# The first graph's adjacency: who copies its turned chunks, and when the later four are turned

## The diff under test

The first pair of products now comes after the turning of chunks 0 to 3 alone. Chunks 4 and 5 are turned between the two pairs of step 0, chunks 6 and 7 between step 0 and step 1; after the latter TensorE waits until ScalarE has copied all four. ScalarE copies chunks 1 and 3, VectorE chunks 0 and 2, and ScalarE does so before it makes the first high parts. Its copies of chunks 4 to 7 come after the high parts of steps 0 and 1.

```diff
@@ flip (TensorE)
                     if HC <= c < HC + 2:
-                        pe.wait_ge(adj_turned, c - 1)
+                        pe.wait_ge(adj_turned, HC)
@@ flip_late (TensorE)
                     if (s, u) == (0, 1):
+                        flip(HC)
+                        flip(HC + 1)
+                    if (s, u) == (1, 0):
                         flip(C - 2)
                         flip(C - 1)
-                    if (s, u) == (1, 0):
                         pe.wait_ge(late_turned, HC)
 
                 pe.wait_ge(const_ready, 3)
-                for c in range(C - 2):
+                for c in range(HC):
                     flip(c)
                 run_of(0, 0, flip_late)
@@ ScalarE
-                for j, c in ((0, HC), (1, HC + 2)):
+
+                for c in (1, 3):
+                    act.wait_ge(adj_flipped, c + 1)
+                    act.activation(adjT[:, :, c * P:(c + 1) * P], flipped(c), ACT.Copy).then_inc(adj_turned, 1)
+                for j in range(2):
                     prepare(0, j, 0)
                     prepare(0, j, 1)
+                for c in range(HC, C):
                     take_flipped(c)
-                    take_flipped(c + 1)
                 prepare(0, 2, 0)
@@ VectorE
-                for c in range(HC):
+                for c in (0, 2):
                     dve.wait_ge(adj_flipped, c + 1)
                     dve.tensor_copy(adjT[:, :, c * P:(c + 1) * P], flipped(c)).then_inc(adj_turned, 1)
```

## What the kernel has to compute

```python
scores = x.mean(axis=1) @ router_w + router_b
top1 = jnp.argmax(scores, axis=-1)
W = expert_w[top1]
support = jnp.einsum('bnh,bhk->bnk', x, W)
out = jnp.einsum('bnm,bmk->bnk', adj, support)
...
y = (out - m) * inv * bn_gamma[top1][:, None, :] + bn_beta[top1][:, None, :]
x = _layernorm(x + jax.nn.relu(y), axis=-1)
```

## Where the time went without the edit

| | before |
|---|---|
| median of 3 executions | 2896.55 us (2896.07 to 2898.09) |
| the profiled execution's own time | 2896.99 us |
| its span in the trace | 2895.3 us |
| TensorE (matmul) busy | 2658.2 us, 92% |
| VectorE busy | 2521.3 us, 87% |
| ScalarE busy | 1663.9 us, 57% |
| TensorE's share of the chain that ended last | 85% |
| busy in 0 to 17 us: TensorE, VectorE, ScalarE | 9.19, 8.47, 5.90 us |
| busy in 17 to 30 us: TensorE, VectorE, ScalarE | 13.00, 10.49, 7.17 us |

### Profiler output for the unedited kernel

How to read it: one execution, slowest core, us unless ns; L and a number is a source line. 1 busy time by engine, 2 the same in 40 slices (tenths; PEclk the granted TensorE clock), 3 DMA queues, 4 the chain that set the end, 5 groups by cost and what they waited for, 6 DMA issues and landing times.

```text
span 2895.3 us, 37120 instructions
## 1 busy us (share of the span) xinstructions
PE 2658.2 (92%) x11843; PEld 2220.2 (77%) x11843; DVE 2521.3 (87%) x2819; ACT 1663.9 (57%) x1825; POOL 201.8 (7%) x283
## 2 busy tenths in 40 slices
PE   8999999999999999999999999999999999554444
PEld 7888888888888888888888888888888887444433
DVE  8998989797989898989898898989797988997777
ACT  5455555555455646465646455555545465887766
POOL 1000000000000000000000000000000001111111
PEclk9999999999999999999999999999999999676666
DMA  6645455554555454545454545445454434999999
GB/s 197 160 143 127 150 116 167 116 174 116 150 132 152 123 147 136 130 139 129 150 118 152 124 144 123 152 116 174 116 174 113 134 146 177 389 427 427 427 426 394
DMA packets 192333, 528.97 MB, mean 183 GB/s; under 512 B 15986, under 2 KB 77618, under 8 KB 160562
## 3 DMA queue, kind: packets, MB, share of 16 engines
q1 hardware_dynamic: 156898, 341.46, 35.3%
q0 software_dynamic: 18432, 67.12, 12.5%
q10 hardware_dynamic: 16976, 120.07, 10.0%
HBM read 398.56 MB, written 130.02 MB: 183 GB/s over the span
## 4 chain that ended last, share of the span: by engine, by line
PE 85%; SPq 6%; ACT 4%; DVE 2%; DMA 2%; issue 1%; ACTq 0%; POOL 0%; DVEq 0%; POOLq 0%
PE acc L430 84%; SPq L318 4%; SPq L315 2%; ACT x_piece L700 2%; DMA out_piece<-outT_scratch 1%; DVE x_piece L1068 1%; DVE ln_stats L1071 1%; ACT out_piece L679 1%; ACT out L679 1%; ACT zT L679 0%; DMA adj_first<-in_adj 0%; ACTq L253 0%; PE acc L509 0%; PE acc L474 0%; DVE ln_mv L1076 0%
## 5 line engine op out<-in xcount | busy, mean ns | idle before, releaser
L430 PE MATMUL acc<-t_hi,s_hi 128*128 128x512 f32 x3584 | 1394.8, 389 | 0.0
L430 PE MATMUL acc<-t_hi,s_lo 128*128 128x512 f32 x3584 | 1394.2, 389 | 0.0
L430 PE MATMUL acc<-t_lo,s_hi 128*128 128x512 f32 x3584 | 1394.2, 389 | 0.0
L430 PEld LDWEIGHTS acc<-t_hi,s_hi 128*128 128x128 f32 x3584 | 672.8, 188 | 140.0 <-issue 0.2
L430 PEld LDWEIGHTS acc<-t_lo,s_hi 128*128 128x128 f32 x3584 | 672.8, 188 | 139.5
L430 PEld LDWEIGHTS acc<-t_hi,s_lo 128*128 128x128 f32 x3584 | 672.7, 188 | 139.7
L800 DVE TENSOR_TENSOR s_lo<-l,s_hi 128x1024 fp32r<-128x1024 f32 x384 | 467.8, 1218 | 235.3 <-ACT s_hi L555 234.2
L555 ACT ACTIVATE s_hi<-l 128x1024 fp32r<-128x1024 f32 x384 | 404.5, 1053 | 333.6 <-PE acc L430 322.2
L574 ACT ACTIVATE t_hi<-zT 128x1024 fp32r<-128x1024 f32 x192 | 201.4, 1049 | 121.2 <-DVE zT L763 121.2
L747 DVE STREAM_TRANSPOSE adjT<-adj_raw 128x1024 f32<-128x1024 f32 x120 | 258.1, 2151 | 0.0
L574 ACT ACTIVATE t_hi<-adjT 128x1024 fp32r<-128x1024 f32 x192 | 201.7, 1051 | 87.2 <-DVE adjT L763 86.3
(11 more groups left out here) (112 smaller groups left out, 1922.8 us busy)
## 6 DMA issues: line engine op xcount, KB each, us to landing
out<-in_x POOLq DMA_DIRECT2D x128, 512.0 KB, 5.4
l<-in_L_gnn_expert_w SPq DMA_DIRECT2D x64, 1024.0 KB, 5.4
x_piece<-in_x SPq DMA_DIRECT2D x64, 1024.0 KB, 34.7
l<-in_x SPq DMA_DIRECT2D x63, 1024.0 KB, 6.0
adj_raw<-in_adj SPq DMA_DIRECT2D x480, 128.0 KB, 4.1
outT_scratch<-out ACTq DMA_DIRECT2D x60, 1024.0 KB, 4.9
out_y<-x_piece ACTq DMA_DIRECT2D x52, 1024.0 KB, 9.7
zT<-outT_scratch SPq DMA_DIRECT2D x20, 1024.0 KB, 35.1
```

The lines of the kernel that those rows point to most:

```text
L430: last = pe.matmul(acc[bank_set][:, i, :], st[q][:, t, rows], mv[q][:, t, :], start=(first and t == 0 and n == 0), stop=(close and t == 1 ...
```

## Expected

TensorE was taken to bound this part, so a shift of its start comes out whole at the end. Wait +1.1, turning +1.9 and start -1.1 made about +2 us; forecast 2898.8 us (+0.08%), between 2896.2 and 2901.4.

## Timing with the edit

Change in run time: +0.13%.

| | before | after |
|---|---|---|
| median of 22 executions each | 2896.64 us (2895.70 to 2899.42) | 2901.06 us (2899.24 to 2902.95) |
| the profiled execution's own time | 2896.99 us | 2901.19 us |
| its span | 2895.3 us | 2899.5 us |

The ratio is 1.0013, with a 95% interval of 1.0007 to 1.0019: slower by some 4 us, and less than 0.2%.

The account below looks back on a forecast made before the run.

Parts of the forecast that it names:

- Two more chunks between the pairs: TensorE, between the second and third pair: turning chunks 6 and 7 there adds 1.94 us, counted as +1.9 us.
- The wait for ScalarE's copy of chunk 7: TensorE ahead of the third pair, which writes chunk 7's banks: it waits about 1.1 us for ScalarE's copy.
- The first pair starting earlier: TensorE's first pair needs only chunks 0 to 3 turned and starts at 16.45, not 17.55: -1.1 us.
- the price of the first pair: TensorE's first pair of products, taken at 5.5 us like every pair: from 16.45 to 22.0 us.
- the strongest way to slower: First steps: VectorE stays a microsecond or two behind TensorE, pauses also cost granted clock; some 6 us, 2903 us.
- The way from there: From chunk 3 turned at 11.90, through copies, high parts and t_lo near 16.4, to the first pair at 16.45.
- VectorE lagging: VectorE's sums on adj start at 32.6, not 29.62; TensorE loses at most half a microsecond at step 2's second pair.
- The sum: Whole kernel: +1.1 us for the wait, +1.9 for the turning, -1.1 for the start, about +2 us.

## Looking back

### Why the prediction was right, and which term was off

**The main cause of the slower time.** Turning chunks 4 to 7 between the pairs (a pair is 24 matmuls, some 5.5 us), and not 6 and 7 alone, puts two more chunks on TensorE's path and a wait behind them, 3.1 us together, and the earlier start of the first pair, which was to pay for part of it, brought 0.3 us. With the later turning alone the kernel took 2900.95 us, with the whole change 2900.86 us on the same chip, against 2896.81 us before. With the split of the copies between ScalarE and VectorE alone it took 2896.98 us, the same as the kernel before beside it.

**Two more chunks between the pairs, forecast at +1.9 us: right.** The 16 transposes of chunks 6 and 7 took from 29.98 to 31.92 us, 1.94 us, between the second and the third pair, where the kernel before had nothing.

**The wait for ScalarE's copy of chunk 7, forecast at +1.1 us: right.** TensorE stood still for 1.14 us, until ScalarE's copy, which ended at 33.01 us, had freed the banks that the third pair writes. The banks are all that it waits for: in the code steps 0 and 1 both read the left half of adjT, which is chunks 0 to 3, and not 4 to 7 as the description of the kernel before has it, and chunks 4 to 7 are first read for step 2.

**The first pair starting earlier, forecast at -1.1 us: this term was mis-sized; it brought -0.3 us.** The step that failed is the price of the first pair, put at 5.5 us as if TensorE came to it at full clock. It took 7.31 us. TensorE had paused 4.54 us for t_lo (the low part of an operand, which VectorE makes last), and the granted clock stood at 0.50 from 16 to 18 us. The kernel before had a pause too, 2.1 us for the data of chunk 4, and ran at half clock behind it, but what ran then was the turning of chunks 4 and 5: 3.58 us for 16 transposes that take 1.94 at full clock. These two numbers stood in the rows read before the forecast. Moving that turning away moved the slow stretch onto the first pair. I had named lost clock in the strongest way to slower, but behind waits for VectorE that did not come, and not behind the pause that the change lengthens.

The start itself was better than forecast, and that was chance: 15.57 us, where I had 16.45 and the kernel before 17.55 (or 17.21, by its first matmul's record). I had t_lo end near 16.4 and it ended at 15.42, since TensorE finished chunk 3 at 11.04 in this execution and not at 11.90. The way from there was as forecast, 4.5 us. The pair ended at 22.87 against 23.16. Had chunk 3 been turned at 11.90, as before the change, it would have ended near 11.90 + 4.53 + 7.31 = 23.7 by my estimate, later than before the change. So the earlier start is no sure gain at all: in an execution of the later turning alone, with chunk 3 turned at 11.93 and 6.8 us of half clock, the first pair ended at 24.00.

That the clock makes the difference was tested: with the pause filled by idle transposes, the clock stayed at 1.00, the first pair took 5.73 us, and the third pair came 20.43 us after chunk 3 was turned, not 22.01. The kernel took 2899.25 us, 2.3 us over the kernel before beside it. The Trainium skill, "TensorE: Matmul & The Clock Gate", section "What's actually happening", says that the throttled state is the default and that activity releases it; this case's traces agree (half clock behind pauses of 2.1 and 4.5 us, none behind the wait of 1.14 us).

**The split of the copies does not bring the start forward.** ScalarE's copies come ahead of its high parts, as forecast. From the end of chunk 3's turning to the first pair it is 4.53 us in all three traces of kernels with the split and the later turning, and 4.25 and 4.01 us in the two with the later turning alone. The medians do not show it: 2900.86 us with the split, 2900.95 without.

**VectorE lagging, forecast at half a microsecond at most: right.** Its sums on adjT start at 33.15 in place of 29.62 us, and TensorE never waits for it after that in the multiplying part.

**The sum.** By first matmuls of the third pair, the end of the second pair is 0.27 us earlier (29.98 against 30.25), the two chunks and the wait take 3.07 us (29.98 to 33.05), and the first step behind the wait is 0.11 us slower (0.34 us from first to second matmul, where 0.23 is usual). Together that is 2.9 us. The products near the end lie 2.99 us later. I had forecast 2.2 us (2898.8 less 2896.55; the terms alone made 2.0), and the measured medians differ by 4.4 and 4.05 us. About 0.8 us of what the forecast lacks is the first pair.

**What is left, about 1 us, is not settled.** One source of scatter is shown: how long the half clock lasts and when the first chunks are turned changes between executions of one kernel, and put the third pair of the later turning alone at 32.92 us in one and at 34.18 us in another. The kernel before scatters too: the turning of chunk 4, which waits for its data, began at 13.98 us in its trace and at 14.28 and 14.36 us in two kernels that start like it. The last stage, where transfers set the pace, adds its own: the growth of the span less the shift of the products was +1.2, -0.2, -0.9 and +0.3 us in the four profiled executions of the kernels with the later turning and no filler. A kernel with nothing but a 3 us filler ahead of the third pair came out only 2.0 us over before. With few profiled executions I can't say how the medians divide between these.

**The time.** 2901.06 us lies in the range of 2896.2 to 2901.4 us, near its upper end, and within 0.2% of before, as forecast. The way was right and two of the terms were, but the rise was twice the 2.2 us forecast: that it still lies in the range is owed to the range's width, 2.6 us to each side.

### What to carry to other kernels

Work that stands in TensorE's half-clock stretch behind a pause is not simply "in the way": here, when it was taken out, the next work paid for the same stretch. When a start is moved ahead, price what follows the pause at the slow pace that the trace shows, and look at what fills the pause; of 2 us of earlier start, 0.3 were left here. And work moved from a gap to a place between dense products costs its full length, here 1.94 us, and, where the next product writes its banks, the rest of the copy that must free them, here 1.14 us. Before, chunks 6 and 7 were turned one pair earlier, and the copies were hidden: they ended at 26.01 us, some 4 us before the pair behind them did.

### What the runs showed of the hardware that I had not expected

At the very start of the kernel the transposes run at about half pace, and the profile's clock column does not say so. In one execution of the later turning alone the chain has its first 16 in 3.61 us, where 16 take 1.94 us at full clock and took 3.58 at half clock:

```profile
5.80 3.61 PE acc L474 x16
```

In the kernel before, in windows of turning work alone (stretch us, length, TensorE, weight loads, clock, DMA share, GB/s), 4 or 5 transposes stand in each half microsecond until about 11 us (one that crosses a border counts on both sides), at a clock shown as 1.00, and then 7:

```profile
9.50:10.00 0.50, 0.50 (x4) 0.50 (x3) 1.00 1.01 393
...
11.00:11.50 0.50, 0.50 (x7) 0.50 (x6) 1.00 1.06 426
```

In the profiled execution of the kernel after, the quicker pace is there from 9 us on:

```profile
8.50:9.00 0.50, 0.50 (x4) 0.50 (x3) 1.00 0.94 221
...
9.50:10.00 0.50, 0.50 (x7) 0.50 (x6) 1.00 1.04 389
```

That is why chunk 3 was turned at 11.04 there and at 11.90 before, and in another execution, where the quicker pace came near 11.5 us, at 12.36. The moment is not the kernel's: the later turning alone had chunk 3 turned by 11.17 us in one execution and by 11.93 in another. That the slow pace is the same half clock as behind a pause is my reading of the pace; no column shows it. So a start-up of a few microseconds carries a scatter of about one microsecond that no single trace shows.
